# Lead-in of a token-mixer and experts kernel redone, and its gate groups moved two steps later

## The chip, the cores and the metric

One core of a Trainium2 chip runs the whole program. The metric is the device time of one execution in microseconds. TensorE (PE) multiplies, VectorE (DVE) and GpSimd (POOL) work elementwise, ScalarE (ACT) computes activations and moves results out of PSUM, SyncE (SP) issues most DMAs.

## The reference

There are 8 batches of 750 rows of 256 numbers. Pairs of rows are joined to 375 tokens of 512 features each.

```
h = relu((layernorm_512(x) * gamma + beta) @ W + b)             # token mixer -> 375 x 256
z = layernorm_256(h);  u, delta, B, C = z @ W_in                # W_in: 256 -> 256 + 256 + 64
u = causal conv of 4 taps (u) + conv_b;  delta = softplus(delta)
s_t = s_(t-1) * exp(delta_t * A) + B_t * u_t                    # 32 states per channel, over 375 tokens
y_t = sum over states of s_t * C_t
h = h + (y + u * D) @ W_out
x2 = layernorm_256(h);  p = sigmoid(x2 @ Wg + bg);  g = p where p > 0.5, else 0
h = h + sum over 8 experts of g_e * (relu(x2 @ W1_e + b1_e) @ W2_e + b2_e)     # hidden size 1024
```

## The kernel before

**Work and phases.** The experts' products run in float16 with each factor split into a high and a low part, three products for one. A phase is one batch's experts: 64 steps of 8 experts by 8 hidden blocks of 128. In a step PE computes the hidden block (`first`, 6 matmuls into Z), ACT applies relu twice (h32 and its float16 high part, `relu`), POOL subtracts to get the low part (`low`), and three steps later PE multiplies by W2 (`second`, 9 matmuls into O). Every 8 steps ACT empties O with the gate as scale (`evacuate`) and POOL adds it up (`gather`).

**The mixer beside it.** The state scans of batch f+1 run beside phase f. DVE's program is a list of batches (`batch`): for each state n and each half h of the channels it multiplies B's row (`drive`), scans (`scan`) and multiplies C's row (`weigh`). ACT computes exp(delta*A) for it (`decays`, three states ahead at most), POOL adds the 32 products (`mixer`, L1213), SP fetches B's and C's rows. Between states DVE does small work for other batches: statistics of the next x, sums, relu and normalising of the next tokens by tile (`normalise`, L941), and for the batch before it `residual` (L1000), `residual_rows` (L1014, the normalised x2), `rows_low` (L1021), `gate_sum` and `gate_rows` (L1035).

**What sets the order.** PE, ACT and POOL follow a common clock of steps, written out by hand. Constants AT_... say at which step t of a batch's own timeline a piece runs; t = TURN + s is step s of the batch's phase, so t = 64 is step 58 of the phase before and AT_WT = 74 is step 4 of its own. AHEAD pieces (tokens, their turn, projections) belong to the batch after the next. Each engine runs its list in order; a wait holds all that stands behind it. DVE's list has its own counters (X2_ROWS = 0: rows of x2 behind the scans of state 0). PE turns tokens at AT_T1 (steps 27, 31, 36 of a phase; L412), the x2 rows at AT_T2 and the gate values at AT_WT (both L394), and multiplies y by W_out at AT_OUT (L469).

**Lead-in.** SP loads constants, x of batch 0 as rows and transposed, and six weight tensors. PE computes beta's product, then, once gamma is multiplied in, the mean over features; DVE corrects the token weights by it (L1153); tokens, their normalising (all three tiles of a kind of operation together) and the projections follow, then convolution and softplus (`boundary`). While batch 0 is scanned, ACT, PE and POOL prepare the 16 weight tensors: square sum, total, scale s_w by a power on POOL (`weight_scale`), high part (TO_HIGH), scaled copy, low part (TO_LOW); tensors 2, 5, 8 and 11 have their low part made by DVE. The relu scales follow at the end (`hidden_scales`, L1268 to L1277); ACT waits for them (hscale_ready) before phase 0. PE's phases 1 to 4 are a loop of two phases per pass, as are batches 1 to 6 of DVE.

## Time and profile before

| | us |
|---|---|
| median of 3 runs (1427.17 to 1428.59) | 1428.4 |
| the profiled execution | 1427.61 |
| its span, first to last instruction | 1425.8 |
| PE busy, 8444 matmuls | 1205.3 (85%) |
| VectorE, ScalarE, GpSimd busy | 1106.2, 1091.9, 1104.6 (77 to 78%) |
| the group that costs most: L567, O<-w_hi | 578.0 |

Shares are averages over a lead-in of some 250 us, in which PE is mostly idle, and eight phases, in which it has little idle time. A busy share near 100% of PE doesn't say that PE sets the pace: its matmuls overlap and their ends are modelled. A row of the timeline shows an instruction with the idle time of its engine before it and what ended it.

### The profile page before, as it was taken

What the parts mean: (1) busy time and instruction counts of PE and PEld (TensorE: products, weight loads), DVE (VectorE), ACT (ScalarE), POOL (GpSimd) and SP (SyncE); (2) the same over time, 40 slices, a digit from 0 to 9 for tenths busy, and PEclk for the clock granted to TensorE, in tenths of its full rate; (3) what the DMA queues carried; (4) which work ended last, traced back from release to release, by engine and by line L of the source; (5) the groups of instructions that cost most, each with busy time, mean ns of one, the idle gap of its engine ahead of it and who ended that gap; (6) DMA issues with size and microseconds to landing.
All of it is one profiled execution on the core that took longest, in us unless ns stands there. A gap on an engine that the chain in (4) does not pass through costs nothing.

```text
span 1425.8 us, 27531 instructions
## 1 busy us (share of the span) xinstructions
PE 1205.3 (85%) x8444; PEld 880.1 (62%) x8444; DVE 1106.2 (78%) x1993; ACT 1091.9 (77%) x2016; POOL 1104.6 (77%) x1070
## 2 busy tenths in 40 slices
PE   5103232999999999999899999999999999999997
PEld 4102121676767666777577776767676677777775
DVE  2888877999899979997989889998999799930000
ACT  1777762888778888887788888887888789966665
POOL 0466674898789878997699879987998789975554
PEclk8555555899999999999999999999999999999999
DMA  8465523433244424432443424332433244400000
GB/s 262 101 213 149 181 69 83 95 95 100 67 117 105 98 50 123 119 89 70 100 116 92 101 67 122 99 99 68 117 105 98 50 107 109 106 7 12 1 1 12
DMA packets 99002, 134.58 MB, mean 94 GB/s; under 512 B 9700, under 2 KB 96167, under 8 KB 98846
## 3 DMA queue, kind: packets, MB, share of 16 engines
q1 hardware_dynamic: 92286, 122.23, 33.6%
q10 hardware_dynamic: 6560, 10.49, 2.2%
q8 instruction: 71, 1.16, 0.3%
q14 instruction: 85, 0.70, 0.2%
HBM read 128.84 MB, written 3.84 MB: 93 GB/s over the span
## 4 chain that ended last, share of the span: by engine, by line
PE 56%; DVE 10%; issue 10%; POOL 10%; ACT 4%; DMA 0%; DVEq 0%; POOLq 0%; ACTq 0%
PE O L567 24%; PE Z L553 23%; POOL y L1213 5%; DVE V L1058 3%; POOL fa L1225 3%; DVE hs L1068 2%; PE C L402 2%; PE C L419 2%; PE C L469 2%; DVE V L1052 1%; POOL fa L1236 1%; PE C L476 1%; ACT fa L757 1%; ACT decay L736 1%; DVE xh L1014 1%
## 5 line engine op out<-in xcount | busy, mean ns | idle before, releaser
L567 PE MATMUL O<-w_hi,fa 128*128 128x256 f16 x3072 | 578.0, 273 | 1.0 <-POOL fa L1225 0.9
L1225 POOL TENSOR_TENSOR fa<-fa 128x375 f16<-128x375 f32 x512 | 448.6, 885 | 164.0 <-ACT fa L757 163.9
L1058 DVE TENSOR_TENSOR_SCAN V<-decay,V 128x375 f32<-128x375 f32 x512 | 477.3, 932 | 56.5 <-ACT decay L736 56.1
L1213 POOL TENSOR_TENSOR y<-y,hs 128x750 f32<-128x750 f32 x256 | 422.9, 1652 | 86.6 <-DVE hs L1068 86.1
L755 ACT ACTIVATE fa<-Z,hb_s,zs 128x375 f32<-128x375 f32 x512 | 343.7, 671 | 123.8 <-PE Z L553 122.5
L567 PE MATMUL O<-w_lo,fa 128*128 128x256 f16 x1536 | 419.8, 273 | 0.0
L757 ACT ACTIVATE fa<-Z,hb_s,zs 128x375 f16<-128x375 f32 x512 | 344.5, 673 | 4.0 <-PE O L567 4.0
L567 PEld LDWEIGHTS O<-w_hi,fa 128*128 128x128 f16 x3072 | 301.6, 98 | 65.1 <-POOL fa L1225 5.8
L736 ACT ACTIVATE decay<-dl,chan_s 128x374 f32<-128x374 f32 x512 | 283.7, 613 | 5.4 <-DVE V L1058 4.7
L1052 DVE TENSOR_TENSOR V<-brow,V 128x375 f32<-128x375 f32 x512 | 269.5, 526 | 13.7 <-DMA brow<-bc_kept 13.4
L1068 DVE TENSOR_TENSOR hs<-crow,V 128x375 f32<-128x375 f32 x512 | 274.0, 535 | 1.3 <-POOL y L1213 0.7
L553 PE MATMUL Z<-x2a,w_hi 128*128 128x375 f16 x1024 | 250.0, 327 | 18.9 <-ACT fa L757 13.5
L553 PE MATMUL Z<-fa,w_hi 128*128 128x375 f16 x1024 | 248.2, 325 | 5.0 <-issue 5.0
L567 PEld LDWEIGHTS O<-w_lo,fa 128*128 128x128 f16 x1536 | 150.1, 98 | 39.5 <-issue 0.5
L553 PE MATMUL Z<-x2a,w_lo 128*128 128x375 f16 x512 | 167.2, 327 | 0.0
L553 PE MATMUL Z<-fa,w_lo 128*128 128x375 f16 x512 | 166.4, 325 | 0.0
L1236 POOL TENSOR_TENSOR fa<-fa 125x256 f32<-125x256 f32 x192 | 144.9, 782 | 2.3 <-ACT fa L766 2.3
L553 PEld LDWEIGHTS Z<-x2a,w_hi 128*128 128x128 f16 x1024 | 100.2, 99 | 71.1 <-ACT fa L757 16.1
L553 PEld LDWEIGHTS Z<-fa,w_hi 128*128 128x128 f16 x1024 | 100.0, 99 | 55.5 <-issue 11.8
L536 PE MATMUL O<-ssq,fa 128*128 128x1 f32 x32 | 8.8, 344 | 107.7 <-ACT w_hi L785 99.3
L766 ACT ACTIVATE fa<-O,gcur 125x256 f32<-125x256 f32 x192 | 77.1, 485 | 2.7 <-PE O L567 2.7
L536 PEld LDWEIGHTS O<-ssq,fa 128*128 128x128 f32 x32 | 8.0, 306 | 113.8 <-ACT w_hi L785 89.4
(152 smaller groups left out, 972.8 us busy)
## 6 DMA issues: line engine op xcount, KB each, us to landing
brow<-bc_kept SPq DMA_DIRECT2D x256, 187.5 KB, 3.1
crow<-bc_kept SPq DMA_DIRECT2D x256, 187.5 KB, 3.1
x_tok<-in_x SPq DMA_DIRECT2D x42, 125.0 KB
xu<-in_x_t SPq DMA_DIRECT2D x21, 250.0 KB, 3.4
fa<-in_w ACTq DMA_DIRECT2D x4, 1024.0 KB, 5.4
w_hi<-in_w ACTq DMA_DIRECT2D x3, 1024.0 KB, 7.4
w_lo<-in_w ACTq DMA_DIRECT2D x3, 1024.0 KB, 9.8
out<-fa SPq DMA_DIRECT2D x8, 375.0 KB
```

The lines of the kernel that those rows point to most:

```text
L553: last = mm(Z[:, s % ZR, 0:T], w1p[wp][:, e, k, j * 128:(j + 1) * 128], x2[par][xp][:, k, :], start=(n == 1), stop=(n == 3 * DH))
L567: last = mm(O[:, b, cols], hp[hq][:, s % HR, t * P:t * P + 128], w2p[wp][:, e, j, :], start=(j == 0 and n == 0 and t != 1), stop=(j == HJ ...
L736: fn(decay[:, n % DR, h, 1:T], dl[:, h, 1:T], ACT.Exp, scale=a_s[:, h, n:n + 1]).then_inc(S["decay_ready"], 1)
L755: fn(h32[:, s % HR, :], Z[:, s % ZR, 0:T], ACT.Relu, **args)
L757: fn(hp[0][:, s % HR, 0:T], Z[:, s % ZR, 0:T], ACT.Relu, **args).then_inc(S["relu_done"], 1)
L766: fn(tmp[:, t, :], O[0:P, b, cols], ACT.Copy, scale=gcur[:, t, e:e + 1]).then_inc(S["evac_done"], 1)
L1052: v.tensor_tensor(drv[:, h, :], brow[:, n % 2, :], u[:, h, :], ALU.mult).then_inc(S["driven"], 1)
L1058: v.tensor_tensor_scan(drv[:, h, :], decay[:, n % DR, h, :], drv[:, h, :], 0.0, ALU.mult, ALU.add).then_inc(S["scan_done"], 1)
L1068: v.tensor_tensor(hs[:, n % SL, h, :], crow[:, n % 2, :], drv[:, h, :], ALU.mult).then_inc(S["weighed"], 1)
L1213: g.tensor_tensor(y[:, :, :], y[:, :, :], hs[:, n % SL, :, :], ALU.add).then_inc(S["y_added"], 1)
L1225: g.tensor_tensor(hp[1][:, s % HR, 0:T], h32[:, s % HR, :], hp[0][:, s % HR, 0:T], ALU.subtract).then_inc(S["lo_done"], 1)
L1236: g.tensor_tensor(acc[:, t, :], acc[:, t, :], tmp[:, t, :], ALU.add).then_inc(S["acc_done"], 1)
```

## The change

- The raw token weights get a buffer of their own (in fa behind the ones). PE computes the mean with gamma broadcast as the other factor and beta's product straight from the raw weights; DVE multiplies gamma in meanwhile. SP waits for x of batch 0 before it issues the remaining constants and the weights.
- The tokens of batch 0 are finished tile by tile. The projections go in the order rows, u and delta of half 0, u and delta of half 1, with softplus and convolution by halves (`first_projections`, `first_boundary`).
- The tensors' steps in batch 0 are closer together (50 for 52) and high, copy and low parts come one step later behind the square. The power of the bias runs at step 12, the relu scales at step 57, from the weights' scales and totals by products instead of two powers.
- For batch 0 alone, x2's rows, low part and gate work stand earlier in DVE's batch 1 (`soon`, the FIRST_ constants). DVE's loop covers batches 2 to 5; 1 and 6 are written out.
- First x2 turn from t = 63 to 64, gate turn and gates from 74 to 76, bias products from 76, 78 to 78, 80, start of the accumulator from 80 to 82.

The diff, one blank per level of indentation, without the names of semaphores, a size check and the banks that `spare` no longer gives:

```diff
@@ -55,17 +55,18 @@
...
 AT_ABS, AT_EXP, AT_LN = 48, 49, 50
-AT_OUT, AT_T2, AT_GATE = (58, 59), (63, 65), 67
+AT_OUT, AT_T2, AT_GATE = (58, 59), (64, 65), 67
 TURN = 70
-AT_GEXP, AT_WT, AT_B2 = 70, 74, (76, 78)
-AT_GATES, AT_INIT = 74, 80
-POST = 81
+AT_GEXP, AT_WT, AT_B2 = 70, 76, (78, 80)
+AT_GATES, AT_INIT = 76, 82
+POST = 83
 
...
 X2_POWER = 61
+FIRST_ROWS, FIRST_LOW, FIRST_GATE_SUM, FIRST_GATE_ROWS = 0, 1, 3, 4
 
@@ -73,7 +74,8 @@
...
 
-TO_TOTAL, TO_HIGH, TO_COPY, TO_LOW = 2, 3, 4, (5, 6)
+TO_TOTAL, TO_HIGH, TO_COPY, TO_LOW = 2, 4, 5, (6, 7)
+AT_BIAS, AT_HIDDEN = 12, 57
 
@@ -101,7 +103,7 @@
...
 
- return 0 if t == 1 else 1 + (t - 2) * 52 // (2 * E - 2)
+ return 0 if t == 1 else 1 + (t - 2) * 50 // (2 * E - 2)
 
@@ -205,6 +207,7 @@
...
   ones = fa[:, 2 * 2048:2 * 2048 + 128]
+  tokw_raw = fa[:, 2 * 2048 + 128:2 * 2048 + 128 + FK * D].rearrange("p (k n) -> p k n", k=FK)
   h32 = fa[:, 0:HR * T].rearrange("p (r t) -> p r t", r=HR)
@@ -294,7 +294,7 @@
...
   consts = [(chan_s, chan),
-      (tokw_s, tok_w.rearrange("(k p) n -> p k n", p=128)),
+      (tokw_raw, tok_w.rearrange("(k p) n -> p k n", p=128)),
       (tokb_s, tok_b.unsqueeze(0)),
@@ -366,6 +366,7 @@
...
       sp.dma_start(place(0, j)[0], x_t[0, j]).then_inc(S["xT_in"], 16)
+     sp.wait_ge(S["x_in"], 16 * NT)
     sp.dma_start(dst[tuple(slice(None) for _ in dst.shape)], src).then_inc(
@@ -597,25 +598,29 @@
...
    for k in range(FK):
-    mm(C[0:P, 0:D], bet_s[:, k:k + 1].broadcast_to([128, P]), tokw_s[:, k, :], start=(k == 0), stop=False)
-   mm(C[0:P, 0:D], one.broadcast_to([1, P]), tokb_s, start=False, stop=True).then_inc(S["beta_psum"], 1)
+    last = mm(C[:, 0:D], gam_s[:, k:k + 1].broadcast_to([128, 128]), tokw_raw[:, k, :], start=(k == 0),
+        stop=(k == FK - 1))
+   last.then_inc(S["mean_psum"], 1)
+   for k in range(FK):
+    mm(Z[0:P, 0, 0:D], bet_s[:, k:k + 1].broadcast_to([128, P]), tokw_raw[:, k, :], start=(k == 0), stop=False)
+   mm(Z[0:P, 0, 0:D], one.broadcast_to([1, P]), tokb_s, start=False, stop=True).then_inc(S["beta_psum"], 1)
    pe.wait_ge(S["ones_ready"], 1)
    pe.wait_ge(S["tokw_ready"], 1)
-   pe.wait_ge(S["tokb_ready"], 1)
-   for k in range(FK):
-    last = mm(C[:, 0:D], ones, tokw_s[:, k, :], start=(k == 0), stop=(k == FK - 1))
-   last.then_inc(S["mean_psum"], 1)
-   pe.wait_ge(S["tokw_ready"], 2)
    for j in range(NT):
...
    pe.wait_ge(S["const_in"], N_CONST)
-   for t in range(AT_BC, max(AT_U) + 1):
-    ahead(0, -t)
-   for t in range(AT_BC, max(AT_U) + 1):
-    ahead_out(0, -t)
+   pe.wait_ge(S["xT1_ready"], NT)
+   pe.wait_ge(S["tokb_ready"], 1)
+   project_rows(0, C[:, :])
+   for h in range(DH):
+    project(0, "u_psum", 0, h, V[:, 1 + h, :])
+    project(0, "delta_psum", D, h, Z[:, h, :])
+   pe.wait_ge(S["bcx_ready"], 1)
+   pe.wait_ge(S["u_padded"], DH)
+   pe.wait_ge(S["dx_ready"], DH)
    for t in range(-EARLY, TURN):
@@ -683,11 +688,27 @@
...
     if abs(s) == AT_EXP:
-     act.wait_ge(S["act_step"], ACT_STEPS * b + 1)
+     act.wait_ge(S["act_step"], ACT_STEPS * (b - 1) + 1)
      fn(sp_s[:, :, :], sp_s[:, :, :], ACT.Exp, scale=-1.0).then_inc(S["act_step"], 1)
     if abs(s) == AT_LN:
-     act.wait_ge(S["act_step"], ACT_STEPS * b + 2)
+     act.wait_ge(S["act_step"], ACT_STEPS * (b - 1) + 2)
      fn(sp_s[:, :, :], sp_s[:, :, :], ACT.Ln, bias=1.0).then_inc(S["sp_ready"], 1)
+
+   def first_projections():
+
+    act.wait_ge(S["bc_psum"], 1)
+    fn(bcx[:, :], C[0:2 * NS, 0:T], ACT.Copy).then_inc(S["bcx_ready"], 1)
+    for h in range(DH):
+     act.wait_ge(S["u_psum"], h + 1)
+     fn(up0[h][:, KC - 1:], V[:, 1 + h, 0:T], ACT.Copy).then_inc(S["u_padded"], 1)
+     act.wait_ge(S["delta_psum"], h + 1)
+     fn(dx[:, h, :], Z[:, h, 0:T], ACT.Copy).then_inc(S["dx_ready"], 1)
+     act.wait_ge(S["dx_ready"], h + 1)
+     fn(sp_s[:, h, :], dx[:, h, :], ACT.Abs).then_inc(S["act_first"], 1)
+     act.wait_ge(S["act_first"], ACT_STEPS * h + 1)
+     fn(sp_s[:, h, :], sp_s[:, h, :], ACT.Exp, scale=-1.0).then_inc(S["act_first"], 1)
+     act.wait_ge(S["act_first"], ACT_STEPS * h + 2)
+     fn(sp_s[:, h, :], sp_s[:, h, :], ACT.Ln, bias=1.0).then_inc(S["sp_first"], 1)
 
@@ -729,8 +750,12 @@
...
         act.wait_ge(S["a_cleared"], 1)
-       act.wait_ge(S["delta_ready"], b + 1)
+        act.wait_ge(S["delta_first"], 1)
+       else:
+        act.wait_ge(S["delta_ready"], b + 1)
       for h in range(DH):
+       if n == 0 and h == 1 and isinstance(b, int) and b == 0:
+        act.wait_ge(S["delta_ready"], 1)
        if n >= DR or not (isinstance(b, int) and b == 0):
@@ -838,8 +863,7 @@
...
     tokens_turned(0, j)
-   for t in range(AT_BC, max(AT_U) + 1):
-    ahead(0, -t, 0)
+   first_projections()
    total_out(0)
@@ -956,31 +980,50 @@
...
      token_sum(0, 0, j)
-    for j in range(NT):
      token_relu(0, 0, j)
-    for j in range(NT):
      dve.wait_ge(S["h0n_ready"], j + 1)
      v.bn_stats(st[:, j, :], h0[0][:, j, :]).then_inc(S["h_step"], 1)
-    dve.wait_ge(S["h_step"], NT)
-    for j in range(NT):
+     dve.wait_ge(S["h_step"], 2 * j + 1)
      v.bn_aggr(mv[:, j, :], st[:, j, :]).then_inc(S["h_step"], 1)
-    dve.wait_ge(S["h_step"], 2 * NT)
-    v.tensor_scalar(ve[:, :], mv[:, :, 1], EPS, None, ALU.add).then_inc(S["hvar_ready"], NT)
-    dve.wait_ge(S["hrstd_ready"], NT)
-    for j in range(NT):
-     v.tensor_scalar(place(0, j)[0][0:P, 0:D], h0[0][:, j, :], mv[:, j, 0:1], rs[:, j:j + 1],
-         ALU.subtract, ALU.mult).then_inc(S["xhat1_ready"], 1)
+     dve.wait_ge(S["h_step"], 2 * j + 2)
+     v.tensor_scalar(ve[:, j:j + 1], mv[:, j, 1:2], EPS, None, ALU.add).then_inc(S["hvar_ready"], 1)
+     if j > 0:
+      first_normal(j - 1)
+    first_normal(NT - 1)
+
+   def first_normal(j):
+
+    dve.wait_ge(S["hrstd_ready"], j + 1)
+    v.tensor_scalar(place(0, j)[0][0:P, 0:D], h0[0][:, j, :], mv[:, j, 0:1], rs[:, j:j + 1],
+        ALU.subtract, ALU.mult).then_inc(S["xhat1_ready"], 1)
+
+   def first_boundary():
+
+    dve.wait_ge(S["pad_zeroed"], 1)
+    for h in range(DH):
+     dve.wait_ge(S["u_padded"], h + 1)
+     for k in range(KC):
+      if k == 0:
+       tap = v.tensor_scalar(u[:, h, :], up0[h][:, 0:T], cw_s[:, h, 0:1], cb_s[:, h:h + 1],
+              ALU.mult, ALU.add)
+      else:
+       dve.wait_ge(S["tap_done"], KC * h + k)
+       tap = v.scalar_tensor_tensor(out=u[:, h, :], in0=up0[h][:, k:k + T],
+               scalar=cw_s[:, h, k:k + 1], in1=u[:, h, :],
+               op0=ALU.mult, op1=ALU.add)
+      tap.then_inc(S["tap_done"], 1)
+     dve.wait_ge(S["sp_first"], h + 1)
+     v.scalar_tensor_tensor(out=dl[:, h, :], in0=dx[:, h, :], scalar=0.0, in1=sp_s[:, h, :],
+             op0=ALU.max, op1=ALU.add).then_inc(
+              S["delta_ready" if h else "delta_first"], 1)
 
...
 
-    dve.wait_ge(S["sp_ready"], b + 1)
-    if not (isinstance(b, int) and b == 0):
-     dve.wait_ge(S["decay_ready"], 2 * NS * b)
+    dve.wait_ge(S["sp_ready"], b)
+    dve.wait_ge(S["decay_ready"], 2 * NS * b)
     v.scalar_tensor_tensor(out=dl[:, :, :], in0=dx[:, :, :], scalar=0.0, in1=sp_s[:, :, :],
...
     dve.wait_ge(S["u_padded"], DH * (b + 1))
-    if isinstance(b, int) and b == 0:
-     dve.wait_ge(S["pad_zeroed"], 1)
     for k in range(KC):
@@ -1084,6 +1127,7 @@
...
 
+    soon = isinstance(b, int) and b == 1
     if after:
@@ -1097,6 +1141,8 @@
...
      drive(b, n, 1)
+     if soon and n == FIRST_ROWS:
+      residual_rows(b - 1, 1 - par)
      for j in range(NT):
@@ -1105,7 +1151,7 @@
...
       y_begin(b)
-     if after and n == GATE_SUM:
+     if after and n == (FIRST_GATE_SUM if soon else GATE_SUM):
       gate_sum(b - 1)
@@ -1121,11 +1167,11 @@
...
        x_moments(b + 1, j)
-     if after and n == X2_ROWS:
+     if after and not soon and n == X2_ROWS:
       residual_rows(b - 1, 1 - par)
-     if after and n == X2_LOW:
+     if after and n == (FIRST_LOW if soon else X2_LOW):
       rows_low(b - 1, 1 - par)
-     if after and n == GATE_ROWS:
+     if after and n == (FIRST_GATE_ROWS if soon else GATE_ROWS):
       gate_rows(b - 1)
@@ -1141,31 +1187,37 @@
...
    last.then_inc(S["pad_zeroed"], 1)
-   dve.wait_ge(S["beta_psum"], 1)
-   v.tensor_copy(tokb_r[:, :], C[0:P, 0:D]).then_inc(S["tokb_ready"], 1)
-   v.tensor_tensor(tokw_s[:, :, :], tokw_s[:, :, :], gam_s.unsqueeze(2).broadcast_to([128, FK, D]),
-       ALU.mult).then_inc(S["tokw_ready"], 1)
+   dve.wait_ge(S["tok_in"], N_TOK)
+   v.tensor_tensor(tokw_s[:, :, :], tokw_raw[:, :, :], gam_s.unsqueeze(2).broadcast_to([128, FK, D]),
+       ALU.mult).then_inc(S["gamma_done"], 1)
    first_inputs()
-   dve.wait_ge(S["tokb_ready"], 1)
-   dve.wait_ge(S["tokw_ready"], 1)
+   dve.wait_ge(S["gamma_done"], 1)
    dve.wait_ge(S["mean_psum"], 1)
...
    last.then_inc(S["tokw_ready"], 1)
+   dve.wait_ge(S["beta_psum"], 1)
+   v.tensor_copy(tokb_r[:, :], Z[0:P, 0, 0:D]).then_inc(S["tokb_ready"], 1)
+   dve.wait_ge(S["tokb_ready"], 1)
    first_tokens()
...
    v.tensor_reduce(ssq[:, 2, :], hb_s[:, :, :], AX.X, ALU.add).then_inc(S["ab_done"], 1)
-   boundary(0)
+   first_boundary()
    batch(0, 0, True, False)
    count[0] = within[0]
-   with dve.Fori(1, NB - 1, 2) as i:
+   base[0], within[0] = count[0], 0
+   batch(1, 1, True, True)
+   with dve.Fori(2, NB - 2, 2) as i:
     for m in range(2):
...
      within[0] = 0
-     batch(i + m, 1 - m, True, True)
+     batch(i + m, m, True, True)
      assert within[0] == STEPS_OF_BATCH
+   base[0] = count[0] + (NB - 3) * STEPS_OF_BATCH
+   within[0] = 0
+   batch(NB - 2, 0, True, True)
    base[0] = count[0] + (NB - 2) * STEPS_OF_BATCH
@@ -1258,15 +1310,20 @@
...
      pool.wait_ge(S["ws_ready"], t + 1 - sum(n < t for n in BY_VECTOR))
+     if e >= E - 2:
+      lows_done(pool, max(n for n in range(2 * E) if SLOT[n] == 3 + 2 * kind) + 1)
     g.tensor_tensor(lo, raw[SLOT[t]][:, part_of], hi, ALU.subtract).then_inc(S["wlo_done"], 1)
 
+   def bias_norms():
+
+    pool.wait_ge(S["bias_total"], 1)
+    step(g.tensor_tensor(fb[:, :], ssr[:, 2, :], exps[:, 1:2].broadcast_to([128, E]), ALU.pow))
+
    def hidden_scales():
 
-    pool.wait_ge(S["bias_total"], 1)
-    pool.wait_ge(S["total_ready"], 2 * E)
+    pool.wait_ge(S["scale_done"], 2 * E)
     for kind in range(2):
-     step(g.tensor_tensor(i_w[:, kind, :], ssr[:, kind, :], exps[:, 1:2].broadcast_to([128, E]), ALU.pow))
-    step(g.tensor_tensor(fb[:, :], ssr[:, 2, :], exps[:, 1:2].broadcast_to([128, E]), ALU.pow))
+     step(g.tensor_tensor(i_w[:, kind, :], ssr[:, kind, :], s_w[:, kind, :], ALU.mult))
     step(g.tensor_scalar(ih[:, :], i_w[:, 0, :], 16.0, 1.0, ALU.mult, ALU.mult))
@@ -1289,8 +1346,9 @@
...
    x_power(0)
-   pool.wait_ge(S["hvar_ready"], NT)
-   g.tensor_tensor(rs[:, :], ve[:, :], nhalf[:, :], ALU.pow).then_inc(S["hrstd_ready"], NT)
+   for j in range(NT):
+    pool.wait_ge(S["hvar_ready"], j + 1)
+    g.tensor_tensor(rs[:, j:j + 1], ve[:, j:j + 1], nhalf[:, 0:1], ALU.pow).then_inc(S["hrstd_ready"], 1)
    pool.wait_ge(S["tok_in"], N_TOK)
@@ -1308,11 +1366,14 @@
...
       weight_low(n, 0)
-   hidden_scales()
-   lows_done(pool, 2 * E)
-   for n in range(2):
-    last = g.memset(hp[n][:, :, T:HW], 0.0)
-   last.then_inc(S["hpad_zeroed"], 1)
+    if t == AT_BIAS:
+     bias_norms()
+    if t == AT_HIDDEN:
+     hidden_scales()
+     lows_done(pool, 2 * E)
+     for n in range(2):
+      last = g.memset(hp[n][:, :, T:HW], 0.0)
+     last.then_inc(S["hpad_zeroed"], 1)
 
```

## Rows read from the trace of the kernel before

**Rows 1.** Page, the span in 40 slices: granted clock in tenths, DMA rate.

```profile
PEclk8555555899999999999999999999999999999999
GB/s 262 101 213 149 181 69 83 95 95 100 67 117 105 98 50 123 119 89 70 100 116 92 101 67 122 99 99 68 117 105 98 50 107 109 106 7 12 1 1 12
```

**Rows 2.** Timeline, hand-over to phase 0: start, us, engine, line, idle before and releaser.

```profile
222.34 1.03 DVE L1014 TENSOR_SCALAR xh<-h,mv,rs 125x256 f32<-125x256 f32 x3
234.47 0.88 DVE L1021 TENSOR_TENSOR x2a<-xT,x2a 128x750 f16<-128x750 f32 x1
241.63 3.36 POOL L1268 TENSOR_TENSOR i_w<-ssr,exps 128x8 f32<-128x8 f32 x2
250.17 0.20 POOL L1314 MEMSET fa<- 128x36 f16 x2
251.27 0.94 DVE L1058 TENSOR_TENSOR_SCAN V<-decay,V 128x375 f32<-128x375 f32 x1 [7.65 <-ACT decay L736]
251.57 0.64 ACT L755 ACTIVATE fa<-Z,hb_s,zs 128x375 f32<-128x375 f32 x1
```

**Rows 3.** Timeline of VectorE: residual adds and two waits in the scans.

```profile
215.20 0.96 DVE L1000 TENSOR_TENSOR h<-h,xh 125x768 f32<-125x768 f32 x1 [3.28 <-ACT xh L699]
289.20 0.94 DVE L1058 TENSOR_TENSOR_SCAN V<-decay,V 128x375 f32<-128x375 f32 x1 [2.06 <-ACT decay L736]
828.92 0.96 DVE L1000 TENSOR_TENSOR h<-h,xh 125x768 f32<-125x768 f32 x1 [5.13 <-ACT xh L699]
910.54 1.60 DVE L941 TENSOR_SCALAR sp_s<-h,mvn,rsn 125x256 f32<-125x256 f32 x1 [1.46 <-POOL rsn L1194]
```

**Rows 4.** Timeline of TensorE: its waits in the phases.

```profile
328.02 0.40 PE L412 MATMUL C<-ident,sp_s 125*128 125x125 f32 x2 [0.89 <-DVE sp_s L941]
381.58 0.51 PE L394 MATMUL C<-ident,xh 125*128 125x125 f32 x3 [1.70 <-DVE xh L1014]
406.68 0.48 PE L394 MATMUL C<-ident,ssr 125*8 125x125 f32 x3 [2.65 <-DVE ssr L1035]
702.71 0.49 PE L553 MATMUL Z<-fa,w_hi 128*128 128x375 f16 x2 [3.02 <-issue]
934.07 0.41 PE L412 MATMUL C<-ident,sp_s 125*128 125x125 f32 x2 [0.90 <-DVE sp_s L941]
1137.62 0.70 PE L394 MATMUL C<-ident,xh 125*128 125x125 f32 x3 [2.03 <-DVE xh L1014]
```

**Rows 5.** Windows, 408 to 410: us, busy PE, PEld, DVE, ACT, POOL, PEclk, DMA, GB/s.

```profile
408.00:410.00 2.00, 2.00 (x10) 1.23 (x9) 2.00 (x5) 1.43 (x3) 2.00 (x2) 0.50 0.28 83
```

**Rows 6.** Timeline of the head, 5 to 46 us.

```profile
11.64 3.77 SPq L369 DMA_DIRECT2D row_s<-in_b  x1
13.76 0.69 DVE L948 BATCH_NORM_STATS2 st<-sp_s 125x6 f32<-125x512 f32 x1 [1.97 <-DMA dl<-in_x]
16.14 1.42 DVE L1153 SCALAR_TENSOR_TENSOR tokw_s<-C,tokw_s 128x256 f32<-128x256 f32 x4
25.29 0.43 DVE L913 TENSOR_TENSOR h<-h,tokb_r 125x256 f32<-125x256 f32 x1 [1.30 <-ACT h L650]
28.97 1.06 DVE L971 TENSOR_SCALAR hs<-h,mv,rs 125x256 f32<-125x256 f32 x3 [1.03 <-POOL rs L1293]
31.51 2.73 PE L426 MATMUL C<-xT,wbc_s 128*64 128x375 f32 x4 [0.34 <-ACT xT L655]
45.99 0.55 DVE L1052 TENSOR_TENSOR V<-brow,V 128x375 f32<-128x375 f32 x1
```

**Rows 7.** Waits, 46 to 215: us in total, times, longest.

```profile
ACT w_hi L797 <- POOL s_w L1251: 29.0, 12, 6.2
DVE V L1058 <- ACT decay L736: 14.7, 9, 3.2
```

**Rows 8.** Timeline, last cycle with scans: one wait of GpSimd, one of TensorE.

```profile
1163.11 1.78 POOL L1213 TENSOR_TENSOR y<-y,hs 128x750 f32<-128x750 f32 x1 [0.23 <-DVE hs L1068]
1252.84 0.28 PE L567 MATMUL O<-w_hi,fa 128*128 128x256 f16 x1 [0.77 <-POOL fa L1225]
```

7 lines of the change are left out of this document (2 added, 5 removed).

## The prediction

> **What bounds the kernel now.** I read the busy shares first, then the stretches, the waits of each engine, and the order in time around each wait that keeps coming back. The lead-in ends late: the granted clock of TensorE is half for most of the first sixth, full after it [rows 1], and the first relu starts at 251.57 us [rows 2]. Behind it come eight phases of the experts, of which phase f shares the engines with the scans of batch f+1.
>
> In a phase I follow a cycle from one residual add of VectorE to the next. The adds start at 215.20 and 828.92 [rows 3]; there are eight, and the others that I use are at 372.57, 523.95, 675.02, 978.55 and 1128.35. Each cycle has two halves, with TensorE's third turn of tokens between them (328.02, 934.07 [rows 4]; also at 479.47, 630.54, 784.45 and 1083.73). From add to turn it is 112.8, 106.9, 106.6, 109.4, 105.2 and 105.2 us; from turn to add 44.5 in all six. At the turn TensorE waits 0.89 us for VectorE's rows [rows 4], so VectorE ends the first half and TensorE the second. TensorE's two other standing waits lie in the first half: 1.70 at the turn of the x2 rows (six times, 10.5 us in all) and 2.65 at the gate turn (four times, 10.3 in all) [rows 4]. Taking them away gives nothing by itself, because TensorE would wait that much longer at the third turn. What they do cost is what reaches VectorE: after the 2.65 wait the granted clock is 0.50 for a stretch [rows 5], ScalarE's exponentials come late, and VectorE idles for them. The first half is 106.9 there, against 105.2 where a like wait (2.56) left the clock at 1.00.
>
> **Head, up to the first drive (45.99 [rows 6]).** (a) Mean and bias products now read the raw weights, so VectorE scales gamma at about 5.3 us and TensorE's mean is ready near 9. This frees only 0.1 us: VectorE is held by the x rows (13.76) and starts the correction at 16.14 [rows 6]. (b) SP holds win, weights and the rest until x has landed. x may land as before (0 us gained), or as early as its place in issue order: 1.35 MB up to its last byte, at 262 GB/s [rows 1] from about 3 us on, is 8.2, so 5.5 us sooner. I take 1.9, since 13.76 is the nearer row and packets of the later loads did run beside it. The Trainium skill ("DMA: Bandwidth & Descriptors", Queues, rings and completion order) says that a tile's load is split over the largest number of engines up to 16 that divides its outer dimension; for 125 rows that is 5, and then x is bound by its own five engines and the hold gains nothing: my sum would be 1.9 us more. The row of 13.76 does not exclude it, and rival C has it. (c) From the third tile's sum (25.29) to its normalised rows (28.97+1.06=30.03) is 4.74 [rows 6]. By tiles, one sum, relu, stats, aggregate, add, power and normalise are left: 0.34+0.3+0.4+0.2+0.3+0.6+0.4, about 2.5. Gained 2.2; the other tiles hide behind TensorE's products of the tiles after them. Bounds 1.2 and 3. (d) From the first projection (31.51) to the drive (45.99) is 14.48 [rows 6]. The five projections still take 8.6; u of half 1 is ready at +7.3 and copied by +8.4; behind it stand four taps in a row (2.8) and one half delta (0.5), so about +11.9: gained 2.6. The taps of half 0 hide behind the projections. (e) Against it: the held loads. b2 was issued from 11.64 to 15.41 [rows 6]; now SP starts 7 us later, constants land near 25 (the projections need them at 27.4) and six weights fill the queues ahead of the write and read of B and C. I charge 1.2 us (0 to 4). Head: 1.9+2.2+2.6-1.2 = 5.5, bounds 1.5 and 11.
>
> **Batch 0 (46 to 215).** VectorE idles 14.7 us for exponentials, and ScalarE 29.0 for weight scales from GpSimd [rows 7]. A scale now has one step more before it is used, the last tensors come two steps sooner, the last bias power is out of the way. But of the 29.0 most is ScalarE ahead of VectorE, and the last exponential now stands behind the last weight copy (2.0). I take 3.0 of the 14.7. Bounds: -3 (one copy and a later last add of y) and 10.
>
> **Hand-over to phase 0.** GpSimd computes the relu scales from 241.63 to 250.17; the relus start at 251.57 and VectorE, idle for 7.65 us, scans on at 251.27 [rows 2]. Moved behind the last weight, the scales take some 4 us in GpSimd's idle time before the residual. That removal alone would leave TensorE's input: x2's low part ended at 235.3. The rows of x2 go from 222.34 to about 220.0 (GpSimd's power ends 218.9), and the low part from state 3 to state 1, about 228 [rows 2]. Next late is ScalarE's sixth exponential ahead of the relu, which needs the scan of state 3: 235.3, so the relu starts near 236.4, 15 us sooner. TensorE needed 75.5 us from there to the third turn; 236.4-215.2+75.5 = 96.7 after the residual. VectorE needs 112.8 less its idle of 7.65, 2.06 [rows 3] and 1.46 (at 304.50, as at 910.54 [rows 3]): 101.6. VectorE still ends the half: gained 11.2, bounds 7.6 and 16.
>
> **Cycles 1 to 5.** The x2 turn moves one step (about 2 us) later, over its wait of 1.70; the gate turn two steps (about 4.2), over 2.65; bias product and accumulator start move with it, and nothing waits for them before the gather of step 12. GpSimd then reaches the power of the first token tile sooner, and VectorE's 1.46 there [rows 3] and its 0.1 to 0.3 for exponentials go. The 1.7 at 879 is for a DMA of B's row and stays. Undisturbed half: 105.2-1.6 = 103.6, so 1.6 each in cycles 4 and 5; with the clock held, 3.3 and 3.0 in cycles 1 and 2. In cycle 3 TensorE stands 3.02 and 1.98 us without any releaser at the head of its loop's second pass (the first in [rows 4]); that stays, and 1.9 is gained. Sum 11.4. Low end 0 (TensorE's wait merely changes place), high end 23.9: all waits in them, 18.8, and three stretches of low clock at 1.7.
>
> **From the last cycle (1128.35) to the end.** TensorE's 2.03 at 1137.62 [rows 4] with the low clock behind it is 3.7, but GpSimd waits for VectorE at 1163.11, is full from there on, and TensorE waits for it (0.77) at 1252.84 [rows 8]. I take 0.3 (0 to 3.7).
>
> **Sum.** 5.5+3.0+11.2+11.4+0.3 = 31.4 us. The profiled execution took 1427.6 (span 1425.8, 1.8 around it), 0.8 under the median of the runs. 1427.6-31.4 = 1396.2, as a median 1397.0.
>
> **Rivals.** (A) TensorE bounds the whole phase, so each wait removed is a gain: for it the lack of idle time in its slices, against it the 0.89 at the third turn. 23.9+3.7 in place of 11.4+0.3: 1381.1. (B) The waits move to the third turn, grow to 3 us, and the clock falls there, in the half that TensorE ends. The low stretch costs 1.7 us (1.66 between 106.9 and 105.2), in six cycles 10: 1407. For it: waits of 2.55 to 3.0 were followed by 0.50 in three phases (the first in [rows 5]). Against: part of the wait would spread over GpSimd's adds, which lag VectorE too. The Trainium skill ("TensorE: Matmul & The Clock Gate", HAM oscillation) warns that waits between bursts let the clock fall; the 0.50 after 406.68 agrees. (C) The held loads: x lands as before and B, C and weight 0 come late behind the weights. Head 2.0 instead of 5.5, batch 0 -2 instead of 3: 1405.5. (D) The change doesn't do what it says: relus still wait (for the padding or the gate values), so phase 0 gains only its 3.5 of later idle: 1404.7. (E) Slower: place, TensorE after the third turn; if the clock stays at half there, a stretch of L us loses L/2. From 10.5 us in each of six cycles (31.4/6 = 5.2 lost) the kernel is slower; at 15 it is 1397+45 = 1442. Against it: the low stretches inside phases cost 1.7 each so far.
>
> **Chances.** Forecast 0.56, A 0.10, B 0.14, C 0.12, D 0.05, E 0.03. Own range of the forecast 1390 to 1402; to hold 8 of 10 it reaches 1384 (most of the way to A) and 1409 (over B and C). 0.2% is about what a measurement of this kernel tells from no change (3 us). Faster 0.95 (all but E and what I overlooked), same 0.02, slower 0.03.
>
> **What would show it.** First drive near 40.5, residual of batch 0 near 206.7, first relu some 21 us after it. Halves of 101.6, then 103.6, and 44.5 after the turn. No wait at the gate turn, 2 to 3 us at the third turn, no idle before the first token rows on VectorE. If the second half is 46, B holds; if TensorE does not wait at the third turn, A; x's first statistics at 13.8 or later speak for C. The forecast is wrong if the first half does not follow VectorE.

## The result: 1413.4 us, half of the gain that was forecast

The changed kernel takes 1413.42 us (median of 4 runs, 1412.76 to 1413.60), the kernel before 1428.49; the ratio is 0.9898 with a 95% interval of 0.9883 to 0.9914. It is faster by 15 us, 1.0%. The forecast was 1397.0 with a range of 1384 to 1409: the sign was right, the size was not, and the time lies 4 us outside the range.

The first lines of the page of after, which answer to [rows 1]:

```profile
span 1411.8 us, 27299 instructions
PE 1209.2 (86%) x8444; PEld 874.9 (62%) x8444; DVE 1108.3 (79%) x1996; ACT 1092.8 (77%) x2019; POOL 1106.0 (78%) x1072
PEclk8555556999999999999999999999999999999999
```

The busy times are those of before to within 6 us: what changed is idle time. The stretch at half clock ends a little sooner: the seventh and eighth slice have 0.6 and 0.9 where they had 0.5 and 0.8.

The span is 14.0 shorter (1425.8 to 1411.8), and the residual adds of VectorE (L1000 before, L1043 after) say where. After has them at 210.78, 359.48, 510.22, 660.87, 812.56, 963.33, 1114.00 and 1251.04.

| stretch | before | after | gain | forecast |
|---|---|---|---|---|
| up to the first drive | 45.99 | 42.05 | 3.9 | 5.5 |
| first drive to batch 0's residual | 169.2 | 168.7 | 0.5 | 3.0 |
| cycle 0 (phase 0) | 157.4 | 148.7 | 8.7 | 11.2 |
| cycles 1 to 5, sum | 755.8 | 754.5 | 1.3 | 11.4 |
| cycle 6 and the rest | 297.4 | 297.8 | -0.3 | 0.3 |

Head, in the timeline of after; the rows answer to [rows 6] (start, duration, engine, line, operation, in brackets the idle time before it and its releaser):

```profile
12.44 0.69 DVE L972 BATCH_NORM_STATS2 st<-sp_s 125x6 f32<-125x512 f32 x1 [5.85 <-DMA dl<-in_x]
14.80 1.42 DVE L1197 SCALAR_TENSOR_TENSOR tokw_s<-C,tokw_s 128x256 f32<-128x256 f32 x4
32.08 0.52 SPq L331 DMA_DIRECT2D bc_kept<-bcx  x1
38.50 0.35 SPq L339 DMA_DIRECT2D brow<-bc_kept  x1
42.05 0.55 DVE L1095 TENSOR_TENSOR V<-brow,V 128x375 f32<-128x375 f32 x1 [1.88 <-DMA brow<-bc_kept]
```

x is there 1.3 us sooner. This instant varies between executions: the first statistics start at 12.2 to 13.3 in the kernels with the hold, and at 13.76, 14.19 and 14.34 in the three without it (before, e12, e2). SyncE's write of B and C is issued at 32.08, but the row that reads it only at 38.50: the wait of 1.88 is for that row.

End of batch 0 and hand-over, timeline of after, against [rows 2, 3]:

```profile
195.51 1.77 POOL L1265 TENSOR_TENSOR y<-y,hs 128x750 f32<-128x750 f32 x1 [0.73 <-DVE hs L1111]
197.24 4.90 POOL L1315 TENSOR_TENSOR w_lo<-fa,w_hi 128x1024 f16<-128x1024 f32 x2
202.10 1.50 POOL L1265 TENSOR_TENSOR y<-y,hs 128x750 f32<-128x750 f32 x1
210.78 0.96 DVE L1043 TENSOR_TENSOR h<-h,xh 125x768 f32<-125x768 f32 x1 [6.38 <-ACT xh L720]
231.33 0.65 ACT L780 ACTIVATE fa<-Z,hb_s,zs 128x375 f32<-128x375 f32 x1
```

The first relu stands 20.55 us behind the residual (36.37 before), as forecast (21). But the residual waits 6.38 where it waited 3.28: GpSimd makes the last tensor's low part, two halves of 2.45, ahead of the last y add.

Cycle 0 of after has a stretch at half clock from 243 to 247, which not all kernels with the same steps have. Windows of after and of e7 there, columns as in [rows 5]:

```profile
243.50:246.50 3.00, 3.00 (x14) 1.76 (x12) 3.00 (x7) 1.19 (x2) 3.00 (x3) 0.50 0.66 126
```

```profile
243.50:246.50 3.00, 3.00 (x25) 2.14 (x24) 3.00 (x7) 1.80 (x4) 3.00 (x3) 1.00 0.53 129
```

TensorE waited 2.25 us for GpSimd just before in both. Cycle 0 is 148.7 with the stretch (after) and 147.0 without it (e7).

Now one undisturbed cycle, the fifth, which starts at 978.55 before and at 963.33 after. Four rows of before in order of time (timeline; the third and fourth are GpSimd's power of x's variance and the first token row of ScalarE, which needs it):

```profile
1028.88 1.81 POOL L1220 TENSOR_TENSOR fa<-h,xh 125x768 f32<-125x768 f32 x1
1033.82 0.30 DVE L908 TENSOR_SCALAR xve<-mvx 125x3 f32<-125x3 f32 x1
1041.77 0.88 POOL L1190 TENSOR_TENSOR xrs<-xve,nhalf 125x3 f32<-125x3 f32 x1
1042.73 0.47 ACT L650 ACTIVATE h<-C,xrs 125x256 f32<-125x256 f32 x1 [3.08 <-issue]
```

The same place after, with the y add ahead of the accumulator start, and the turn that closes the first half:

```profile
1013.45 0.55 DVE L1095 TENSOR_TENSOR V<-brow,V 128x375 f32<-128x375 f32 x1 [1.66 <-DMA brow<-bc_kept]
1014.53 1.78 POOL L1265 TENSOR_TENSOR y<-y,hs 128x750 f32<-128x750 f32 x1 [2.02 <-DVE hs L1111]
1017.93 1.80 POOL L1272 TENSOR_TENSOR fa<-h,xh 125x768 f32<-125x768 f32 x1
1018.26 1.50 DVE L932 TENSOR_SCALAR xve<-mvx 125x3 f32<-125x3 f32 x1
1027.42 0.86 POOL L1242 TENSOR_TENSOR xrs<-xve,nhalf 125x3 f32<-125x3 f32 x1
1028.36 0.47 ACT L655 ACTIVATE h<-C,xrs 125x256 f32<-125x256 f32 x1 [5.72 <-issue]
1045.86 1.60 DVE L965 TENSOR_SCALAR sp_s<-h,mvn,rsn 125x256 f32<-125x256 f32 x1 [1.47 <-POOL rsn L1246]
1069.38 0.40 PE L413 MATMUL C<-ident,sp_s 125*128 125x125 f32 x2 [0.89 <-DVE sp_s L965]
```

Counted from the residual, the accumulator start (L1220, L1272) stood at 50.33 and is now at 54.60, behind the add for which GpSimd idles 2.02; the power of x stood at 63.22 and is at 64.09; the third turn stood at 105.18 and is at 106.05. The cycle is 149.8 before and 150.7 after, longer by the same 0.87. ScalarE's wait at the token row, with relus and exponentials queued behind it, grew from 3.1 to 5.7. It is in every cycle: 3.0 to 3.1 before, 5.7 after, 4.7 in cycles 0 and 3. The waits view of ScalarE from 300 to 1100 us (waiting line, for what, us in all, times, longest), first before, then after:

```profile
ACT h L650 <- POOL xrs L1190: 12.1, 4, 3.0
```

```profile
ACT h L655 <- POOL xrs L1242: 21.7, 4, 5.7
```

The wait is no part of [rows 4], which are TensorE's, and the prediction has no word on it.

### The profile page after: what moved, and what is told of

Read it like the earlier page. It is cut to its first block, busy times and chain, and to the rows that moved or that the text cites. A ratio compares the mean times of both kernels' runs of the same rounds, so it can differ in the third digit from the quotient of the medians.

```text
span 1411.8 us, 27299 instructions
## 1 busy us (share of the span) xinstructions
PE 1209.2 (86%) x8444; PEld 874.9 (62%) x8444; DVE 1108.3 (79%) x1996; ACT 1092.8 (77%) x2019; POOL 1106.0 (78%) x1072
## 4 chain that ended last, share of the span: by engine, by line
PE 37%; issue 21%; POOL 21%; ACT 5%; DVE 4%; DMA 1%; POOLq 1%; ACTq 0%; DVEq 0%
PE O L568 16%; PE Z L554 16%; POOL y L1265 8%; POOL fa L1277 7%; POOL fa L1288 4%; PE C L403 2%; DVE hs L1111 1%; ACT fa L782 1%; DVE V L1101 1%; ACT decay L761 1%; PE C L420 1%; PE C L470 1%; DMA brow<-bc_kept 1%; ACT fa L780 1%; POOL w_lo L1315 1%
## 5 line engine op out<-in xcount | busy, mean ns | idle before, releaser
L554 PE MATMUL Z<-x2a,w_lo 128*128 128x375 f16 x512 | 167.0, 326 | 0.0
```

What stands on the lines that cost most here:

```text
L554: last = mm(Z[:, s % ZR, 0:T], w1p[wp][:, e, k, j * 128:(j + 1) * 128], x2[par][xp][:, k, :], start=(n == 1), stop=(n == 3 * DH))
```

## The experiments

Eighteen kernels, each timed beside the kernel before on the same chip. "Turn" is the third turn of tokens in cycle 5, "power" the power of x in it, both from the residual; "sum" is that of cycles 1 to 5.

| kernel | median, us | ratio to before (95%) | power | turn | sum |
|---|---|---|---|---|---|
| before | 1428.5 | 1 | 63.22 | 105.18 | 755.8 |
| after | 1413.4 | 0.9898 (0.9883-0.9914) | 64.09 | 106.05 | 754.5 |
| e1 start at 80 | 1403.7 | 0.9836 (0.9818-0.9855) | 62.70 | 104.65 | 747.0 |
| e2 before, start at 82 | 1438.6 | 1.0068 (1.0047-1.0088) | 66.54 | 108.54 | 762.6 |
| e3 gate groups as before | 1409.4 | 0.9863 (0.9838-0.9889) | 63.48 | 105.44 | 755.2 |
| e4 store split | 1403.4 | 0.9833 (0.9809-0.9856) | 62.82 | 104.77 | 747.5 |
| e5 variance sum a state later | 1413.6 | 0.9891 (0.9868-0.9915) | 64.14 | 106.12 | 757.6 |
| e6 token power at 28 | 1412.8 | 0.9896 (0.9857-0.9936) | | 105.53 | 755.4 |
| e7 first rows ahead of weights | 1413.0 | 0.9893 (0.9870-0.9917) | | 106.05 | 753.6 |
| e8 last add sooner | 1411.9 | 0.9880 (0.9856-0.9903) | | 105.96 | 754.1 |
| e9 lighter GpSimd | 1400.1 | 0.9805 (0.9783-0.9826) | 62.55 | 104.77 | 748.1 |
| e10 five edits | 1410.0 | 0.9877 (0.9852-0.9902) | | 107.62 | 758.3 |
| e11 four of them | 1413.7 | 0.9914 (0.9886-0.9943) | | 107.84 | 757.5 |
| e12 no hold | 1412.7 | 0.9898 (0.9878-0.9918) | | 106.00 | 753.7 |
| e13 e1+e7+e8 | 1401.6 | 0.9810 (0.9789-0.9830) | | 104.81 | 747.7 |
| e14 e4+e7+e8 | 1402.5 | 0.9819 (0.9796-0.9842) | | 104.86 | 747.9 |
| e15 e13, store sooner | 1400.7 | 0.9807 (0.9784-0.9830) | | 105.63 | 747.7 |
| e16 e15, token power at 28 | 1397.8 | 0.9785 (0.9765-0.9805) | 62.19 | 103.69 | 742.2 |
| e17 x's power at 18 | 1410.9 | 0.9880 (0.9845-0.9916) | 56.44 | 104.76 | 750.4 |
| e18 e16 and e17 | 1396.2 | 0.9775 (0.9746-0.9804) | 54.45 | 102.79 | 744.9 |

### Where the accumulator start stands (e1, e2, e3)

e1, edit to after:

```diff
-AT_GEXP, AT_WT, AT_B2 = 70, 76, (78, 80)
-AT_GATES, AT_INIT = 76, 82
-POST = 83
+AT_GEXP, AT_WT, AT_B2 = 70, 76, (77, 79)
+AT_GATES, AT_INIT = 76, 80
+POST = 81
```

> The kernel after, with only the accumulator start moved back from step 82 to 80 (the bias product's two steps from 78 and 80 to 77 and 79, so that it is ready). Theory G (GpSimd sets the middle of the first half: in the kernel after it idles 2.23 us at residual+49 and then does the 1.82 us of the accumulator start behind the add, so that all behind it up to the first token power is 1.05 late): the start lies in the idle time again, the power comes about 1.0 us sooner after the residual, and cycles 4 and 5 fall from 150.8 and 150.7 to 149.7; in all some 6 us less, 1407 to 1408. Rival P (TensorE's pace sets the half): no change, 1413. Rival W (the bias product one step sooner makes TensorE wait at it again and the clock falls): 1415 or more.

Measured: 1403.7, all cycles from 1 to 5 at 149.2 to 149.9. Timeline of e1, cycle 5 (residual 955.27):

```profile
1004.91 1.82 POOL L1272 TENSOR_TENSOR fa<-h,xh 125x768 f32<-125x768 f32 x1 [0.47 <-DMA out<-fa]
1010.07 0.16 DVE L932 TENSOR_SCALAR xve<-mvx 125x3 f32<-125x3 f32 x1
1017.97 0.86 POOL L1242 TENSOR_TENSOR xrs<-xve,nhalf 125x3 f32<-125x3 f32 x1
1018.92 0.47 ACT L655 ACTIVATE h<-C,xrs 125x256 f32<-125x256 f32 x1 [4.12 <-issue]
1059.92 0.41 PE L413 MATMUL C<-ident,sp_s 125*128 125x125 f32 x2 [0.89 <-DVE sp_s L965]
```

The start fills GpSimd's idle time again, the power of x comes 1.39 sooner and the turn 1.40. Theory G holds in kind; the gain is larger than the 6 us expected, since the start costs 1.4 there and not 1.05, and since cycle 0 (147.1 against 148.7) and cycle 6 (136.3 against 137.0) have it too.

e2 is the mirror of it, `AT_GATES, AT_INIT = 74, 82` and `POST = 83` in the kernel before:

> The kernel before, with only the accumulator start moved from step 80 to 82. Theory G: it moves out of GpSimd's idle time before the add at residual+52.1 and behind that add, all on GpSimd behind it is 1.05 later, cycles 4 and 5 grow from 149.6 and 149.8 to 150.7; cycles 1 to 3 by as much; in all 5 to 6 us more than before, 1434. Rival P (TensorE or VectorE sets the half and GpSimd has slack): 1428.5, no change.

Measured: 1438.6, 10 us slower than before. Cycles 4 and 5 grew by 3.3 each, and the power of x with them (66.54 against 63.22). Half of that is the start. The other half is the low clock, here from 867 to 871 in cycle 4 (window of e2, columns as in [rows 5]):

```profile
868.00:870.00 2.00, 2.00 (x8) 1.03 (x7) 2.00 (x4) 1.70 (x5) 1.50 (x1) 0.50 0.20 43
```

After the gate turn's wait of 2.55, which cycles 4 and 5 of before also have, the granted clock now falls to 0.50 there, a stretch that costs 1.7, while cycles 1 and 2 of e2 have the waits without the fall and stay at 151.3. So which cycles the clock falls in changes with small shifts; what a wait of this length costs is 1.7 in some of them. The rest of the difference is not all the edit's: in the profiled executions cycles 1 to 5 have 6.8 more than before, cycle 0 has 2.0 and cycle 6 0.7, but 2.3 arise ahead of the first residual, which the edit does not touch.

e3 takes all steps of the gate groups back (x2 turn 63, weights' turn 74, bias product 76 and 78, gates 74, start 80) and keeps the new lead-in:

> The kernel after, with all steps of the gate groups as before (x2 turn 63, weights' turn 74, bias product 76 and 78, gates 74, accumulator start 80); the lead-in stays new. Theory G: the waits of 1.7 and 2.6 us and the low clock behind them come back (some 1.7 us in cycles 1, 2 and part of 3), and the 1.05 in each cycle goes: cycles 1 to 5 sum to 755.8 instead of 754.5, in all 1414 to 1417, so the move of the groups brought nearly nothing. What I had forecast (the move brings 11.4 us): 1424.

Measured: 1409.4, below the 1414 to 1417 expected and if anything under after (the intervals just touch). The waits of 1.7 and 2.6 are back, with a stretch of low clock in cycles 1 and 3, and still the sum of cycles 1 to 5 is within 0.7 of after. Phase 0 is better here: its turn is at 101.81 against 104.13. But that is not the move alone, since e3 lacks the stretch at half clock at 243 us, as e7 does (turn 102.46 with the start at 82), and e1 has it (102.54 with the start at 80). Against e1, which has the start at 80 as well but the turns moved, e3 is 8.2 longer in cycles 1 to 5 (4.1 of it in cycle 3, 0.6 and 0.8 in cycles 4 and 5): that is what moving the turns alone brought. The move of the groups as it was made, with the start, cost about as much as it brought.

### What makes GpSimd idle ahead of the add (e4)

```diff
-                    if stored and n == STORE:
-                        store(b - 2)
+                    if stored and n - STORE in range(NT):
+                        store(b - 2, n - STORE)
...
-                sp.dma_start(out_v[b], acc).then_inc(S["out_done"], 16)
+                sp.dma_start(out_v[b, :, j, :], acc[:, j, :]).then_inc(S["out_done"], 16)
```

(with STORE = 9 and the waits counted by tile.)

> The kernel after, with the store of a batch's output (375 KB in one DMA ahead of B's row of state 11) split in three of 125 KB, one in each of the states 9, 10 and 11. Theory S: the row landed 6.9 us after its issue because it stood behind the store; VectorE's wait of 1.87 at residual+50 goes from the six cycles that store or shrinks under 0.5, GpSimd gets its adds 1.5 us or more sooner, the wait for the first token power goes, and TensorE's 0.9 at the third turn bounds the gain: 0.9 to 1.2 us in each of the cycles that store, 1407 to 1409. Rival: the row is late by the latency of its own chain (issue, write, read), whatever stands before it: 1413. Rival D (VectorE was not binding there, GpSimd is full anyway): the wait goes, the cycle stays at 150.7.

Measured: 1403.4. VectorE's waits for B's row at residual+50 are gone, GpSimd idles 0.28 ahead of the add instead of 2.02, and cycles 1, 2 and 4 have 148.7 to 148.8, cycle 5 149.4. That is more than the 0.9 to 1.2 expected, and TensorE still waits 0.89 at the turn, so this wait did not bound the gain. Cycle 3 gained nothing (151.8), and 1.3 us come from the end, where the last store is split too. Cycle 0, in which nothing is stored, is 148.7 as in after: the control within the run. So the 375 KB ahead of the row were the cause of the wait (e15, which only issues the whole store sooner, removes it as well), which the prediction had seen at 879 and left standing as a DMA wait.

### Is it VectorE or GpSimd? (e5, e6, e9)

In after, VectorE's sum of three variances takes 1.50 us, in e1 0.16. It starts 0.33 behind GpSimd's accumulator start and ends with it. That was a rival for all of e1's gain. e5 moves it: `X_VAR = 13`.

> The kernel after, with only VectorE's sum of x's variances (125x3, one tensor_scalar) moved from state 12 to state 13. In the kernel after this instruction takes 1.50 us at residual+54.9 and ends with GpSimd's accumulator start (1.80 us, begun 0.33 before it); with the start two steps sooner it took 0.16, and the cycle was 1.4 shorter. Theory L (VectorE paces the first half, and this one instruction stands still until GpSimd's instruction is over): away from the accumulator start it takes 0.16 to 0.85, and cycles 4 and 5 fall from 150.7 to 149.4 to 150.0; in all 1405 to 1409. Theory G (GpSimd's backlog behind the later accumulator start sets the time of the first token power): the start is where it was, so no change, 150.7 and 1413.

Measured: 1413.6, no change. Timeline of e5 (residual 965.37):

```profile
1023.82 0.38 DVE L932 TENSOR_SCALAR xve<-mvx 125x3 f32<-125x3 f32 x1
1029.51 0.88 POOL L1242 TENSOR_TENSOR xrs<-xve,nhalf 125x3 f32<-125x3 f32 x1
1032.65 0.94 DVE L1101 TENSOR_TENSOR_SCAN V<-decay,V 128x375 f32<-128x375 f32 x1 [1.53 <-ACT decay L761]
1071.49 0.41 PE L413 MATMUL C<-ident,sp_s 125*128 125x125 f32 x2 [0.90 <-DVE sp_s L965]
```

The sum takes 0.38, VectorE is 1.07 ahead, and 9 us later it waits 1.53 for an exponential where it waited 0.38. The power of x and the turn did not move (64.14, 106.12). VectorE's stall is real and was covered.

e6, `H_POWER = (28, 33, 39)`:

> The kernel after, with GpSimd's power of the first token tile at step 28 instead of 29, so ahead of one y add and one low instead of behind them. Theory L (VectorE paces the first half): its wait of 1.47 for this power goes, and its normalise no longer begins just behind a new y add (1.60 us, 0.88 elsewhere); cycle 1.5 to 2.3 shorter, 148.4 to 149.2; in all 1399 to 1404. Rival P (TensorE, 0.9 ahead at the third turn, bounds the gain): 0.9 in each of six cycles, 149.8, 1408, and no wait left at the third turn.

Measured: 1412.8. VectorE's wait of 1.47 is gone, but the turn comes only 0.5 sooner (105.53): the second token power now waits 1.11 for GpSimd. Both numbers expected of theory L and of rival P are missed; the wait was mostly a mark of GpSimd being behind.

e9 halves GpSimd's sums of the experts (`acc[:, t, 0:D // 2]`):

> The kernel after, with GpSimd's sums of the experts over half the columns (the other half of the output is left out): each of the eight groups of three in a cycle gets some 1 us shorter, nothing else changes. Theory G (GpSimd paces the first half: VectorE made 1.07 faster there by e5 only waited longer for an exponential, while GpSimd's times did not move): the first half falls from 106.2 to 104 or less, ScalarE's exponentials and the first token power come sooner, and the cycle is 147 to 149.3; in all 1390 to 1405. Rival V (VectorE or TensorE paces the half, GpSimd only follows): GpSimd idles longer and the cycle stays within 0.4 of 150.7, 1410 or more.

Measured: 1400.1, so the total is inside what G expected; but the first half was to fall to 104 or less and is at 106.0, 105.8 and 105.8 in cycles 1, 2 and 4 (106.2 in after) and at 104.8 in cycle 5. Of the 13 us in all, 3.3 come from cycle 6 and 2.3 each from cycles 0 and 3. Windows of cycle 1 from B's late row to the third turn, after and then e9, columns as in [rows 5]:

```profile
409.84:465.72 55.88, 52.33 (x383) 38.63 (x382) 54.06 (x98) 45.18 (x89) 51.50 (x51) 1.00 0.39 100
```

```profile
407.65:463.04 55.39, 52.36 (x382) 38.50 (x381) 55.38 (x98) 45.11 (x89) 49.46 (x51) 1.00 0.41 102
```

In e9 VectorE's waits for GpSimd and ScalarE in this stretch (1.5 and 0.3) are gone, but it is busy 55.38 of 55.39 us with the same 98 instructions: its three sums of token rows (L937) take 1.33 us each where they took 0.70. So with GpSimd lighter VectorE bounds this stretch, and in cycles 1, 2 and 4 that leaves a gain of only 0.2 to 0.4. As the edit makes VectorE's own instructions longer, e9 is no clean test of which engine sets the half; e1, e2, e4 and e5 are.

In cycle 5 of e9 the power of x came at 62.55 and the turn 42.2 behind it. That led to the relation that the earlier theory lacked. The turn stands behind the power of x by 41.96 (before), 41.96 (after), 41.95 (e1), 42.00 (e2), 41.96 (e3), 41.95 (e4), 41.98 (e5), and in cycle 0 by 41.94 (before: 70.88 and 112.82), 41.95 (after: 62.18 and 104.13), 41.96 (e1: 60.58 and 102.54) and 41.96 (e3: 59.85 and 101.81). ScalarE stands at its first token row until that power is there; with it relus, exponentials and so every engine. That is a reading: the distance alone does not single out this power. GpSimd's power of the first token tile keeps its distance to the turn too (24.11 in cycle 5 of before, after and e1), so all that it shows is that what shifts the half lies at or ahead of the power. With the token power moved (e6, e10, e16) the distance is 41.5, 42.1 and 41.5.

### Is ScalarE's wait the cause? (e17, e18)

e17 moves only that power: `X_POWER = 18` instead of 21. e18 does it in the fastest kernel (e16, below).

> The kernel after, with only GpSimd's power of x's variance moved from step 21 to step 18 (its input is there at residual+56.4, ScalarE reaches the row that needs it at +59.3). Theory X (ScalarE's wait of 5.7 for this power, with relus and exponentials behind it, sets the first half): the wait is under 1, the first half is shorter until VectorE's own work bounds it, which in after has 1.47 + 0.38 of waits left: 104.2 to 105.0 instead of 106.1, cycles 4 and 5 of 148.8 to 149.6, in all 1403 to 1408. Theory G in its old form (the amount of work that GpSimd has up to the first token power decides, whatever its order): the power comes sooner but all behind it 0.9 later, the first half stays at 106.1 or grows by up to 0.9: 1413 to 1418.

Measured: 1410.9. Timeline of e17 (residual 962.22):

```profile
1018.66 0.86 POOL L1242 TENSOR_TENSOR xrs<-xve,nhalf 125x3 f32<-125x3 f32 x1
1021.92 0.28 PE L568 MATMUL O<-w_hi,fa 128*128 128x256 f16 x1 [1.88 <-POOL fa L1277]
1024.84 0.47 ACT L655 ACTIVATE h<-C,xrs 125x256 f32<-125x256 f32 x1 [3.38 <-PE C L403]
1066.98 0.41 PE L413 MATMUL C<-ident,sp_s 125*128 125x125 f32 x2 [0.43 <-DVE sp_s L965]
```

The power is 7.65 sooner, ScalarE passes the row 2.4 sooner and the turn comes at 104.76, 1.3 sooner; cycles 1, 2, 4 and 5 have 149.4 to 149.5, inside the 148.8 to 149.6 expected. So the wait was on the path, with 1.3 of its 5.7 us. GpSimd's two waits for ScalarE behind that row (0.65 at residual+68.8, 0.86 at +73.1 in after) are gone in these cycles. The wait did not fall under 1, as it was to: TensorE now stands 1.88 for GpSimd's low part ahead of the token products. The total misses its range, because cycles 0 and 3 grew by 1.1 and 1.0: there GpSimd's other work is late for the token rows instead (no wait for the first token power, and TensorE waits 1.2 for a low part).

> The kernel with the sooner store and the token power at step 28, and in it the power of x's variance at step 18 too. VectorE's waits there are 1.05 for C's row, 1.11 for the second token power and 0.46 for an exponential, of which only the last goes: Theory X: cycles of 147.2 to 148.0 instead of 148.1, in all 1392 to 1397. Theory G in its old form: no change or up to 0.9 a cycle more, 1398 to 1402.

Measured: 1396.2, against 1397.8 of e16; the intervals overlap (0.9746-0.9804, 0.9765-0.9805). Two cycles have 147.3 and 147.4, the best seen; in cycle 3 a wait of 2.06 at the turn brought a low stretch, 152.6. C's row is 2.3 to 2.6 late in cycles 1, 3 and 4, where e16 had 1.0, 2.65 and 1.0. No difference to e16 is shown, so theory X is borne out in the kernel after alone.

### Head and batch 0 (e7, e8, e12)

e7 issues weights 4 and 5 behind the first rows:

```diff
-            for t in range(2, SR):
+            for t in range(2, SR - 2):
...
                     row(b, par, 1, n)
+                    if isinstance(b, int) and b == 0 and n == 0:
+                        for t in range(SR - 2, SR):
+                            load_weights(t)
```

> The kernel after, with the loads of weights 4 and 5 issued by SyncE behind the write of B and C and their first rows instead of ahead of them. If B's first row is late (first drive 42.05 after a wait of 1.88, write issued 32.08, landed about 38.4) because of the weights queued ahead: write and read take about 3 us each, no wait, first drive at 40.1, residual of batch 0 1.5 to 2 sooner, total 1411.5. If it is late by its own chain: 42.0 and 1413.4. If the moved weights then stand ahead of the rows of states 1 and 2, what is gained comes back as waits there: 1413.

Measured, timeline of e7:

```profile
34.30 0.35 SPq L339 DMA_DIRECT2D brow<-bc_kept  x1
40.23 0.55 DVE L1098 TENSOR_TENSOR V<-brow,V 128x375 f32<-128x375 f32 x1
46.51 0.55 DVE L1098 TENSOR_TENSOR V<-brow,V 128x375 f32<-128x375 f32 x1 [2.00 <-DMA brow<-bc_kept]
```

The row is issued 4.2 us sooner and the first drive is 1.8 sooner: the weights ahead were the cause of the 1.88. Two states later VectorE waits 2.00 for a row behind the same weights, and the residual of batch 0 is at 210.67 against 210.78. The third outcome of the expectation holds: 1413.0. The 1.7 by which cycle 0 is shorter in this execution (146.99) is the missing stretch at half clock and not the edit: e14 has the edit too and 148.75.

e8 lets the second low half of tensor 15 follow the last y add (`TO_LOW[1] + 2` for that tensor):

> The kernel after, with the second half of tensor 15's low part on GpSimd behind batch 0's last y add instead of ahead of it. The add can start at 199.7 instead of 202.1 (VectorE's last product is there at 199.3), so VectorE's wait before batch 0's residual falls from 6.38 to about 4.0 and the residual is 2.4 sooner; the relu scales end at 210 instead of 207.6 and the relus, 20.5 behind the residual, don't wait for them. In all 1411.0. If TensorE or the gates were next late, nothing: 1413.4.

Measured, timeline of e8:

```profile
198.28 2.13 POOL L1315 TENSOR_TENSOR w_lo<-fa,w_hi 128x1024 f16<-128x1024 f32 x1
200.43 2.15 POOL L1265 TENSOR_TENSOR y<-y,hs 128x750 f32<-128x750 f32 x1
209.74 0.96 DVE L1043 TENSOR_TENSOR h<-h,xh 125x768 f32<-125x768 f32 x1 [4.29 <-ACT xh L720]
```

The wait fell from 6.38 to 4.29, near the 4.0 expected, and from first drive to residual it is 167.0 instead of 168.7 (kernels without an edit there lie between 167.6 and 169.3). The relu is again 20.56 behind the residual, so the later scales are hidden. In the total it is 1.5 us at most, and the intervals don't tell it from after.

e12 drops SyncE's hold (`sp.wait_ge(S["x_in"], 16 * NT)`):

> The kernel after without SyncE's hold: projection weights, constants and weights 0 to 5 are issued right behind x again. If the hold is what brought x in 1.34 us sooner (first statistics 12.44 against 13.76): statistics at 13.8, B's first row no longer behind the weights (its wait of 1.88 goes), first drive at 41.5 to 42.5, in all 1412 to 1414.5: the hold is worth nothing net. If x was early for another reason: statistics at 12.4, first drive 40.2.

```profile
14.19 0.69 DVE L971 BATCH_NORM_STATS2 st<-sp_s 125x6 f32<-125x512 f32 x1 [7.46 <-DMA dl<-in_x]
41.88 0.55 DVE L1094 TENSOR_TENSOR V<-brow,V 128x375 f32<-128x375 f32 x1
```

Measured: 1412.7. Without it x is 1.75 later and the row's wait is gone; the first drive is at 41.88 against 42.05. The hold moved x and gained nothing in the kernel after.

### Joined edits (e10, e11, e13 to e16)

e10 joins e1, e4, e6, e7 and e8; e11 leaves e6 out.

> The kernel after with five edits together: accumulator start at step 80 (e1), store split (e4), first token power at step 28 (e6), the loads of weights 4 and 5 behind the first rows (e7), the last y add ahead of tensor 15's second low half (e8). Theory G: e1 and e4 both fill or remove the same idle time of GpSimd before the add at residual+51, so they don't add up: GpSimd's idle time there was 2.0 and the start takes 1.8; with the row in time the idle time is under 0.5 and the start costs 1.5 again. Cycles then 148.3 to 149.0, in all 1397 to 1401. If they add up (1.4 + 1.9 + 0.5 in each cycle): cycles of 146.9, 1389 to 1392.

> As the kernel with the five edits, but with the first token power left at step 29. Theory G: 0.5 longer in each cycle than with it, 148.8 to 149.3, in all 1399 to 1403; if the power's place decides nothing once GpSimd is ahead, the same as with it.

Both were wrong in a way that no theory had: 1410.0 and 1413.7, slower than e1 or e4 alone. Timeline of e10, and its windows behind (columns as in [rows 5]):

```profile
1014.43 1.81 POOL L1276 TENSOR_TENSOR fa<-h,xh 125x768 f32<-125x768 f32 x1 [2.96 <-DMA out<-fa]
1018.83 0.28 PE L572 MATMUL O<-w_hi,fa 128*128 128x256 f16 x1 [3.71 <-POOL fa L1281]
...
1018.00:1024.00 6.00, 5.17 (x28) 3.45 (x29) 5.19 (x9) 1.68 (x4) 6.00 (x8) 0.72 0.37 102
```

The start at 80 writes over what the last tile's store still reads, and e4 issues that store a state later than before: GpSimd stands 2.96 there, TensorE 3.71, and the clock falls. e1 already showed a wait of 0.47 for the store in that place. e13 and e14 take one of the two each, e15 keeps the store whole and issues it between B's and C's row of state 10:

> The kernel after with the accumulator start at step 80 (e1) and the two edits of batch 0 (e7, e8), store as in after. Theory G: cycles 1 to 5 of 149.3 as in e1, and 1 to 2 us less in batch 0: 1401 to 1403.

> The kernel after with the store split (e4) and the two edits of batch 0 (e7, e8), the accumulator start at 82 as in after. Nothing waits for the store there: cycles of 148.8 as in e4, 1401 to 1403.

> As e13, but with the store in one piece issued between B's and C's row of state 10 instead of behind C's, so some 2.3 us sooner (GpSimd's last sum of the phase is done at residual+40.3). It lands near residual+47, so the accumulator start at +50 does not wait, and B's row of state 11, issued at +43.4, is no longer behind it: VectorE's wait for it falls under 0.6. Theory G: GpSimd idles nowhere before the add and the start costs its own 1.5 to 1.8; then start and store don't add up: cycles of 148.6 to 149.0 (0.3 to 0.7 less than e1), 1399 to 1401. If they add up: 147.4, 1393. If C's row of state 10 is now late instead (needed at +47.0): a wait of 1 us or more there and cycles of 149.3.

> As e15, with the first token power at step 28. If VectorE's wait of 1.47 for it is on the path once GpSimd is ahead: 1 us or more less in each cycle than e15. Theory G (the power only changes places with GpSimd's other work, as in e6): 0.3 to 0.5 less in each, or nothing where TensorE's wait at the third turn brings the low clock (as in one cycle of e6).

Measured: 1401.6, 1402.5, 1400.7 and 1397.8. e13 and e14 are as expected, but for cycle 3 of e14 (151.8). In e15 the start waits 0.4 at most, and C's row is now the late one: 2.5 to 2.6 us in cycles 1, 3 and 5 (150.2 to 150.3), 0.5 to 0.7 in cycles 2 and 4, which have 148.45 and 148.5. These two lie just under the 148.6 to 149.0 of "don't add up". e16 is 2.9 us faster than e15; VectorE waits only 1.0 for C's row there in cycles 1 and 5, so not all of that is the token power. In cycles 2 and 4, where these waits are nearly alike, e16 is 0.5 to 0.6 shorter, as theory G had it. It is 0.9785 of before (0.9765 to 0.9805), against 0.9898 (0.9883 to 0.9914) of after: faster than both kernels.

## Why the prediction was wrong, and what of it held

**What bounds a cycle.** The prediction split the first half rightly from the second (44.5 in after too) and was right that TensorE's waits at the x2 and gate turns cost little by themselves (e3 has 4.3 and 4.6 us of them in cycles 4 and 5 and is 0.6 and 0.8 longer there than e1). It named VectorE as the engine that ends the first half, because TensorE waits 0.89 for it at the turn. This step failed: what set the half was GpSimd's work up to the power of x, with ScalarE waiting for it. The turn follows that power by 41.9 to 42.0 us in every cycle of before, after and e1 to e5; a VectorE that was 1.07 faster there (e5) changed nothing, a GpSimd 1.4 (e1) or 1.3 (e4) sooner changed the turn by as much. VectorE is close behind, though: with GpSimd lighter (e9) it bounds the half. The 0.89 and VectorE's 1.46 are what is left over each time, not the bound. ScalarE's wait of 3.0 per cycle at the token row was in the trace of before and was not read.

**Cycles 1 to 5, 11.4 forecast, 1.3 measured.** The step that failed is "nothing waits for" the accumulator start "before the gather of step 12" and "GpSimd then reaches the power of the first token tile sooner". It came later. What was moved was not cost but cover: at step 80 the start lay in GpSimd's idle time ahead of an add, at step 82 behind it. That is 0.9 to 1.1 against before in an undisturbed cycle, and 1.4 against e1. With the start at 80 and the turns moved, the same five cycles sum to 747.0, a gain of 8.8 over before: so by the sum 7.5 of the missing 10.1 are the start's place. By cycles this is in part luck: e1 has no stretch at half clock in cycle 3 and gains 4.0 there where 1.9 were forecast, and 4.8 in the four other cycles where 9.5 were. The rest is that the waits for the power did not go; the wait of 1.47 stands in after and in e1; taken away in e6, it gave 0.5. The part of the 11.4 that was the low clock did come: of the stretches of 0.50 in cycles 1, 2 and 3 only the loop's own in cycle 3 (687 to 691 us) is left.

**Hand-over to phase 0, 11.2 forecast, 8.7 measured.** The mechanism was right: relu 20.55 behind the residual (forecast 21), scales under cover. The half was forecast at 101.6 and is 104.1; with the groups as before (e3) it is 101.8. So the number comes out to 0.2 there, but not for one reason: of the 2.3 that lack in after, moving the start back alone gives 1.6 (e1, 102.5), and the absence of the stretch at half clock at 243 us alone gives 1.7 (e7, 102.5); e3 lacks that stretch as well. The two don't add up, and the prediction had neither.

**Batch 0, 3.0 forecast, 0.5 measured.** VectorE's idle time for exponentials fell by 5.7 (14.7 in [rows 7], 9.0 after), more than the 3.0. Against it stand the last y add behind both low halves, 3.1 more wait at the residual, which stood in the bounds ("a later last add of y") and was given no price of its own; e8 gets 2.1 of it back. Two more things ate the gain and were not in the sum: VectorE's waits for rows of B and C behind the first drive grew from 3.2 to 6.0 (5.7 in e12, which has no hold, so the hold is not their cause; what it is stays open), and the same 236 instructions of VectorE kept it busy for 142.1 us instead of 140.0.

**Head, 5.5 forecast, 3.9 measured.** x came 1.3 sooner (1.9 forecast). The step that failed is (c): the tiles' chain gave 0.9 by the third tile's rows (27.81 against 30.03, of which 1.3 are x's): 2.2 were forecast, and TensorE's token products take 8.04 instead of 7.13 as more of them lie at half clock (mean granted clock 0.67 instead of 0.76). From the first projection to the drive it is 13.24 against 14.48, and without the 1.88 for the row it would be 3.1 less, 2.6 forecast. The held loads cost 1.9 where 1.2 was charged.

**The rivals.** A and B spoke of TensorE's third turn: its wait is 0.89 as before and the second half 44.5, so neither came in after. B's mechanism is real, though: in one cycle each of e6 and e18 TensorE waits 2.05 there, the clock falls and the second half is 46.2. C named the late rows, and that part is real (e7, e12), at 1.9 us in the head; x did come sooner. The Trainium skill's rule on how a load is split over the engines ("DMA: Bandwidth & Descriptors", Why a DMA increments its semaphore by 16 and not by 1), from which I concluded that the hold would move x by nothing, is not borne out in that use: x is at 12.44 with the hold and at 14.19 without. D and E did not come. The rival that did come, a step moved out of GpSimd's idle time, was not among them, though the sentence on the last cycle said of GpSimd that it "is full from there on".

**Open.** Why cycle 3, the head of the loop's second pass, keeps TensorE's 2.7 without a releaser was not tried. In which cycles a wait of 2.5 brings the low clock, and in which not, can't be told from these runs.

## To carry to other kernels

Read the waits of every engine once per cycle, and look for an instant that a later landmark follows at a constant distance over several cycles; the engine that waits last is not always the one that bounds. Such a distance says where a delay enters, not what one instruction is worth: the power moved 7.65 us sooner gave 1.3. Compare durations and the granted clock as well as waits, and several executions of like kernels, before a difference is put down to an edit. Before a step is moved later, look what its engine does at its old and its new place: a step that fills idle time is free; two steps later this one of 1.8 us cost 1.4, and all behind it was late. Two edits that are each good can share a resource (here the store's landing), so a joined kernel needs its own trace.

## What was not expected of the hardware

VectorE's sum of 125x3 took 0.16 us in e1 and 1.50 in four of the five cycles of after, 1018.26 to 1019.76, under a GpSimd instruction from 1017.93 to 1019.73: it ends with it. By lines and forms from 300 to 1100 us (busy, mean ns of one), first after, then e1:

```profile
L932 DVE TENSOR_SCALAR xve<-mvx 125x3 f32<-125x3 f32 x5 | 6.2, 1235 | 0.0
```

```profile
L932 DVE TENSOR_SCALAR xve<-mvx 125x3 f32<-125x3 f32 x5 | 1.1, 223 | 0.0
```

No idle time is shown for it, since the instruction counts as busy while it stands; such a stall is found only by comparing durations. The Trainium skill ("SBUF — State Buffer", Who interferes with whom) says that VectorE and GpSimd share one pair of ports, that a tensor_scalar can need it, and that whoever starts first keeps it for its whole instruction. The rows agree, to 0.03 us at the end. In after it cost nothing, as e5 showed. In e9, where VectorE has no wait left, its longer durations do cost.

A store of 375 KB ahead of a 188 KB row on SyncE's queue made the row land 6.9 us after its issue (855.93 to 862.87 in cycle 4 of after), against a median of 3.1 over all rows.
